# A graph layer in front of a mixture of experts: the first LayerNorm folded into centred weights and a scale, mask columns taken 8 apart, a third row buffer, gates on ScalarE

## What was changed

The input is transposed and projected as it is, without the first LayerNorm's mean and scale: the weights are centred once (each row less its mean), and the node's factor 1/std is applied in the copy of the projection out of PSUM (`wh_copy`). The two attention terms of a node are no longer two more columns of the projection but matmuls of their own (`node_terms`) into a bank of their own, scaled by VectorE (`node_scale`), two batches ahead. The node order within a batch stays as the input has it, so copies of transposed rows are plain, and the mask is taken with its columns 8 apart instead. The row factor of batch b + 1 is begun at the start of batch b instead of in its third and fourth step. The rows for the scatters have three buffers for two. The gates' exponential moves from GpSimd to ScalarE. The weight splits are one to a batch from the third on, for two, and the first mask load is issued before GpSimd's constants.

```diff
+            def center_weights():
+                dve.tensor_reduce(Wmean[:, 0:1], Wg[:, :], AX, ALU.add).then_inc(s_Wsum, 1)
...
+                dve.tensor_scalar(Wc[:, :], Wg[:, :], Wmean[:, 1:2], None, ALU.add).then_inc(s_Wc, 1)
...
             def xn_T(b):
...
-                        i = pe.transpose(o[:, t * P:(t + 1) * P], xn[:, h * TB + t, :], ident[:, :])
+                        i = pe.transpose(o[:, t * P:(t + 1) * P], res[:, b * NT + h * TB + t, :], ident[:, :])
...
+            def node_terms(b):
...
+                    i = pe.matmul(o[:, 2 * t:2 * t + 2], xnT[:, t * P:(t + 1) * P], WTa[:, D:D + 2], start=True, stop=True)
...
-                        i = pe.matmul(o[:, (t % 3) * (D + 2):(t % 3 + 1) * (D + 2)], xnT[:, t * P:(t + 1) * P], WTa[:, :], start=True, stop=True)
+                        i = pe.matmul(o[:, t * P:(t + 1) * P], xnT[:, (g * TB + t) * P:(g * TB + t + 1) * P], WTa[:, 0:D], start=True, stop=True)
...
-                    i = pe.transpose(mT[n % 2][:, t * P:(t + 1) * P], adjm[:, q, t, jt * P:(jt + 1) * P], identb[:, :])
+                    i = pe.transpose(mT[n % 2][:, t * P:(t + 1) * P], adjm[:, q, t, :].rearrange("i (p t) -> i t p", t=NT)[:, jt, :], identb[:, :])
...
+                        i = act.activation(WhA[:, b % 2, g * TB + t, 0:D], o[:, t * P:(t + 1) * P], ACT.Copy, scale=ln1[:, 7, n:n + 1])
...
+            def gate_exp(b):
...
+                act.activation(ed[:, :], dm[:, b, :], ACT.Exp).then_inc(s_ed, 1)
...
-                    act.activation(xnT[:, :].rearrange("d (p t) -> d t p", t=NT)[:, h * TB:(h + 1) * TB, :],
-                                   read_bank("xn", b, h)[:, :].rearrange("d (t p) -> d t p", t=TB), ACT.Copy).then_inc(emptied("xn", b, h), 1)
+                    copy(xnT[:, h * H:(h + 1) * H], read_bank("xn", b, h)[:, :]).then_inc(emptied("xn", b, h), 1)
...
-            SPLITS = [(0, 7)] + [(b, jt) for b in range(1, 5) for jt in (5, 7)]
+            SPLITS = [(0, 5), (0, 7), (1, 4), (1, 7)] + [(b, 6) for b in range(2, 7)]
...
-        xn2 = sb("xn2", [P, 2, NT, RW], F32)
+        xn2 = sb("xn2", [P, 3, NT, RW], F32)
...
                 if b >= 2:
-                    gate_power(b - 2)
-                    scatter(b - 2, 0, NT)
...
+                    scatter(b - 2, 0, TB)
+                    if b + 2 < NB:
+                        load_adj(b + 2)
+                    scatter(b - 2, TB, 2 * NT)
```

More of the change, by code:

```diff
@@ L71, in plan @@
         fills[bank_] += 1
-    plan(("WT",), 5)
-    plan(("Wa",), 6)
-    plan(("bT",), 7)
     plan(("xn", 0, 0), 5)
     plan(("xn", 0, 1), 6)
-    for b in range(-1, NB):
-        if b + 1 < NB:
[L80 to L85, removed]
+    plan(("WT",), 1)
+    plan(("Wa",), 2)
+    plan(("bT",), 3)
+    plan(("ee", 0), 7)
+    plan(("pr", 0, 0), 5)
+    plan(("pr", 0, 1), 6)
+    plan(("mx", 0), 7)
+    plan(("cT", 0), 7)
+    plan(("xn", 1, 0), 5)
+    plan(("xn", 1, 1), 6)
+    plan(("ee", 1), 7)
+    plan(("mx", 1), 7)
+    for b in range(NB):
+        if b + 1 < NB:
+            plan(("pr", b + 1, 0), 5)
+            plan(("pr", b + 1, 1), 6)
             plan(("cT", b + 1), 7)
@@ L89, in gnn_moe_layer @@
             plan(("xn", b + 2, 1), 6)
+        if b >= 2:
+            plan(("rk", b - 2), 7)
         if b >= 1:
-            plan(("x2", b - 1, 0), 7)
-            plan(("x2", b - 1, 1), 5)
-            plan(("lg", b - 1), 6)
+            plan(("x2", b - 1, 0), 5)
+            plan(("x2", b - 1, 1), 6)
+        if b + 2 < NB:
+            plan(("ee", b + 2), 7)
+        if b >= 1:
+            plan(("lg", b - 1), 7)
+        if b + 2 < NB:
+            plan(("mx", b + 2), 5)
     for k in range(K + 2):
@@ L154, in gnn_moe_layer @@
         Wg = sb("Wg", [P, D], F32)
+        Wmean = sb("Wmean", [P, 2], F32)
+        Wc = sb("Wc", [P, D], F32)
         acol = sb("acol", [P, 2], F32)
@@ L247, in gnn_moe_layer @@
         s_tp, s_tpf = sems("s_tp", 8), sems("s_tpf", 8)
-        s_xn = sem("s_xn")
+        s_Wsum, s_Wmean, s_Wc = sem("s_Wsum"), sem("s_Wmean"), sem("s_Wc")
         s_mx, s_diag, s_cM, s_B, s_nB = (sem(n) for n in ("s_mx", "s_diag", "s_cM", "s_B", "s_nB"))
@@ L310, in split_out @@
             def split_out(i):
[L311 to L318, removed]
+                sp.wait_ge(s_wlo, i + 1)
+                sp.dma_start(wsplit[i - 1, :, :, 0:2 * F], wst[:, (i - 1) % 2, :, 0:2 * F].bitcast(F32)).then_inc(s_wst[(i - 1) % 2], 16)
             def row_factor(b):
                 sp.wait_ge(*freed("cT", b))
-                sp.dma_start(crows[b].rearrange("(t j a) -> j t a", t=NT, j=NT), csb[:, :].rearrange("j (t a) -> j t a", t=NT)).then_inc(s_cst, 16)
+                sp.dma_start(crows[b].rearrange("(t p) -> t p", t=NT), csb[:, :]).then_inc(s_cst, 16)
                 sp.wait_ge(s_cst, 16 * (b + 1))
@@ L351, in _ @@
                     sp.dma_start(wsplit[:, :, a, 2 * F:].rearrange("e p w -> p e w"), bw[:, 0:E, a, :]).then_inc(s_bw, 16)
+            row_factor(1)
             raw_weights(1)
[L353 to L358, removed]
+            for b in range(1, NB):
+                if b + 1 < NB:
+                    row_factor(b + 1)
+                if b == 1:
+                    raw_weights(2)
+                    split_out(1)
+                    raw_weights(3)
+                    split_out(2)
+                elif b + 2 <= E:
+                    raw_weights(b + 2)
+                if b >= 2:
+                    split_out(b + 1)
                 store_x2(b - 1)
-                if b < 5:
-                    weights(2 * b - 1)
-            store_x2(NB - 2)
             def load_tile(k):
@@ L463, in load_adj @@
                                    rows[:, k * NT // 2:(k + 1) * NT // 2, :]).then_inc(s_adj[q][k], 16)
+            load_adj(0)
             pool.memset(ident[:, :], 0.0)
@@ L502, in rstd @@
                 half = minus_half[:, 0:L(6).shape[1]]
-                pool.tensor_tensor(L(7), L(6), half, ALU.pow).then_inc(s_pow[k], 1)
-                pool.wait_ge(s_pow[k], n + 1)
-                pool.tensor_tensor(L(3), L(5), L(7), ALU.mult).then_inc(s_rstd[k], 1)
+                if k == 0:
+                    pool.tensor_tensor(L(7), L(6), half, ALU.pow).then_inc(s_rstd[0], 1)
+                else:
+                    pool.tensor_tensor(L(7), L(6), half, ALU.pow).then_inc(s_pow[1], 1)
+                    pool.wait_ge(s_pow[1], n + 1)
+                    pool.tensor_tensor(L(3), L(5), L(7), ALU.mult).then_inc(s_rstd[1], 1)
             def rstd1(group):
@@ L543, in _ @@
             rstd1(3)
+            split_low(0)
             load_adj(2)
             rstd1(4)
+            split_low(1)
             for b in range(1, NB):
                 rstd2(b - 1)
-                if 2 * b - 2 <= E:
-                    split_low(2 * b - 2)
-                if b >= 2:
-                    gate_power(b - 2)
-                    scatter(b - 2, 0, NT)
[L553 to L558, removed]
+                if b == 1:
+                    split_low(2)
+                    load_adj(3)
+                    split_low(3)
+                if b >= 3:
+                    split_low(b + 1)
+                if b >= 2:
+                    scatter(b - 2, 0, TB)
+                    if b + 2 < NB:
+                        load_adj(b + 2)
+                    scatter(b - 2, TB, 2 * NT)
             gate_power(NB - 2)
@@ L587, in _ @@
         def _(pe):
[L588 to L593, removed]
             def xn_T(b):
@@ L597, in xn_T, with parameters @@
                     o = side(pe, "xn", b, h)
-                    pe.wait_ge(s_xn, 2 * b + h + 1 if b else 2)
+                    pe.wait_ge(s_x[b], 16)
                     for t in range(TB):
-                        i = pe.transpose(o[:, t * P:(t + 1) * P], xn[:, h * TB + t, :], ident[:, :])
+                        i = pe.transpose(o[:, t * P:(t + 1) * P], res[:, b * NT + h * TB + t, :], ident[:, :])
                     i.then_inc(filled(("xn", b, h)), 1)
-            def project(b):
[L604 to L608, removed]
-                    o = side(pe, "pr", b, g)
-                    for t in groups_of_3(g):
-                        i = pe.matmul(o[:, (t % 3) * (D + 2):(t % 3 + 1) * (D + 2)], xnT[:, t * P:(t + 1) * P], WTa[:, :], start=True, stop=True)
+            def parameters():
+                pe.wait_ge(s_Wc, 1)
+                pe.transpose(side(pe, "WT")[:, 0:P], Wc[:, :], ident[:, :]).then_inc(filled(("WT",)), 1)
+                pe.matmul(side(pe, "Wa")[:, 0:2], Wc[:, :], acol[:, :], start=True, stop=True).then_inc(filled(("Wa",)), 1)
+                pe.wait_ge(s_brow, 64)
+                pe.transpose(side(pe, "bT")[:, 0:NBR], brow[:, :], ident[0:NBR, 0:NBR]).then_inc(filled(("bT",)), 1)
@@ new lines, in node_terms @@
+            def node_terms(b):
+                o = side(pe, "ee", b)
+                for t in range(NT):
+                    if t % TB == 0:
+                        pe.wait_ge(*freed("xn", b, t // TB))
+                    if b == 0 and t == 0:
```

(146 more changed lines are left out.)

24 lines of the change are left out of this document (4 added, 20 removed).

## The computation

```python
x = x + gnn(layernorm(x), adj, W, a)          # x: 8 batches x 1024 nodes x 128
x = x + ffn(layernorm(x), Wr, W1s, ..., b2p)

def gnn(h, adj_mask, W, a):
    Wh = einsum('bnd,od->bno', h, W)
    e = (Wh @ a[:128])[:, :, None] + (Wh @ a[128:])[:, None, :]
    e = where(e > 0, e, 0.2 * e)
    alpha = softmax(where(adj_mask == 0, -inf, e), axis=-1)   # nan -> 0
    return einsum('bij,bjo->bio', alpha, Wh)

def ffn(x, ...):                               # 8 experts, the 2 best per node, F = 512, and a shared one
    shared = gelu(x @ W1s + b1s) @ W2s + b2s
    topw, topi = top_k(softmax(x @ Wr), 2)     # weights divided by their sum
    return shared + routed(x, topw, topi)
```

## Baseline

| what | before |
|---|---|
| time of the profiled execution | 694.97 us |
| span of the profile | 693.1 us |
| busy PE / PEld / DVE / ACT / POOL | 86 / 72 / 69 / 67 / 56% |
| PE busy in 150 to 175 us / 200 to 225 us | 19.73 / 23.73 us |
| POOL busy in 150 to 175 us / 200 to 225 us | 19.26 / 18.51 us |
| scatters of rows (L528) x128 | 126.1 us, mean 985 ns |
| split on GpSimd (L534) | mean 2358 ns |
| first row factor stored (L322) | 22.11 us |
| first expert product (L708) | 261.42 us |

### Profiler output for the unedited kernel

How to read it: one execution, slowest core, us unless ns; L and a number is a source line. 1 busy time by engine, 2 the same in 40 slices (tenths; PEclk the granted TensorE clock), 3 DMA queues, 4 the chain that set the end, 5 groups by cost and what they waited for, 6 DMA issues and landing times.

```text
span 693.1 us, 12245 instructions
## 1 busy us (share of the span) xinstructions
PE 593.3 (86%) x3772; PEld 496.9 (72%) x3772; DVE 481.4 (69%) x1176; ACT 463.8 (67%) x788; POOL 389.7 (56%) x403
## 2 busy tenths in 40 slices
PE   3688989797889896678896999999999999999875
PEld 3687979787888895556675777777777777777653
DVE  4298576584849787545865667676767677766898
ACT  3758868776764555654575778677768776778662
POOL 5035257787877777711476433555555555657643
PEclk9899999999999999897999999999999999999998
DMA  8698587887957333502557455766676666651687
GB/s 176 205 225 149 131 246 202 262 209 228 238 201 151 118 92 103 187 12 97 178 173 242 168 173 200 232 227 229 227 224 219 218 227 225 230 164 46 260 242 242
DMA packets 51483, 131.29 MB, mean 189 GB/s; under 512 B 11897, under 2 KB 16683, under 8 KB 49371
## 3 DMA queue, kind: packets, MB, share of 16 engines
q1 hardware_dynamic: 40026, 96.67, 42.7%
q0 software_dynamic: 11392, 33.85, 19.9%
HBM read 110.94 MB, written 38.15 MB: 215 GB/s over the span
## 4 chain that ended last, share of the span: by engine, by line
PE 20%; DVE 17%; ACT 9%; issue 7%; DMA 4%; SPq 2%; POOL 1%; DVEq 0%; ACTq 0%
DVE hl L1245 5%; PE bank L708 5%; PE bank L710 5%; PE bank L709 5%; ACT hf L955 4%; PE bank L759 4%; ACT hh L788 3%; DMA wst<-wsplit 3%; DVE adjm L1255 3%; DVE hh L1243 3%; DVE xl L1222 2%; DVE res L1260 1%; POOL xrows L528 1%; DVE res L1265 1%; ACT wraw L968 1%
## 5 line engine op out<-in xcount | busy, mean ns | idle before, releaser
L569 POOL DMA_INDIRECT yrows<-adjm,yslot x156 | 160.2, 1027 | 138.1 <-DVE adjm L1255 99.4
L1245 DVE TENSOR_TENSOR hl<-hf,hh 128x512 fp32r<-128x512 f32 x220 | 161.2, 733 | 109.3 <-ACT hh L788 105.5
L955 ACT ACTIVATE hf<-bank,wst 128x512 f32<-128x512 f32 x156 | 107.3, 688 | 78.7 <-PE bank L710 77.3
L528 POOL DMA_INDIRECT xrows<-xn,sslot x128 | 126.1, 985 | 52.0 <-issue 36.8
L644 PE MATMUL bank<-WhA,PT 128*128 128x129 f32 x1024 | 135.0, 285 | 15.1 <-DVE PT L1042 12.0
L644 PEld LDWEIGHTS bank<-WhA,PT 128*128 128x128 f32 x1024 | 124.0, 197 | 21.3 <-DVE PT L1042 15.6
L1042 DVE SCALAR_TENSOR_TENSOR PT<-R,Bc,bank 128x1024 f32<-128x1024 f32 x64 | 81.0, 1277 | 51.0 <-ACT R L878 38.2
L878 ACT ACTIVATE R<-crow,nBc,Dc 128x1024 f32<-128x1024 f32 x64 | 77.8, 1231 | 31.8 <-DVE PT L1042 28.3
L788 ACT ACTIVATE hh<-hf 128x512 fp32r<-128x512 f32 x118 | 74.6, 632 | 3.7
L955 ACT ACTIVATE hf<-bank,bw 128x512 f32<-128x512 f32 x64 | 43.6, 681 | 38.3 <-PE bank L710 38.2
L708 PE MATMUL bank<-hh,wst 128*128 128x512 f32 x156 | 69.1, 443 | 0.0
(11 more groups left out here) (176 smaller groups left out, 1068.0 us busy)
## 6 DMA issues: line engine op xcount, KB each, us to landing
wst<-wsplit SPq DMA_DIRECT2D x78, 514.0 KB, 4.4
adjm<-in_adj_dram POOLq DMA_DIRECT2D x16, 1024.0 KB, 13.2
xs<-xrows SPq DMA_DIRECT2D x39, 264.0 KB, 4.9
wsplit<-wst SPq DMA_DIRECT2D x8, 1024.0 KB, 11.8
adjm<-yrows SPq DMA_DIRECT2D x16, 512.0 KB, 5.4
res<-in_x_dram SPq DMA_DIRECT2D x8, 512.0 KB, 6.4
crow<-crows SPq DMA_DIRECT2D x8, 512.0 KB, 4.0
xcols<-x2T SPq DMA_DIRECT2D x8, 512.0 KB, 3.2
```

The lines of the kernel that those rows point to most:

```text
L528: pool.indirect_dma_start(xrows, bass.IndirectOffsetOnAxis(ap=sslot[:, q, c, t:t + 1], axis=0), xn2[:, q, t, :], None).then_inc(s_scat[b], 16)
L569: pool.indirect_dma_start(yrows, bass.IndirectOffsetOnAxis(ap=yslot[:, i % NM, t:t + 1], axis=0), ys[:, i % NYS, t, :], None, bounds_check ...
L955: act.activation(hf[:, g % 3, :], hps[g % NC][:, :], ACT.Gelu, bias=bias(k, 0, c)).then_inc(s_hf, 1)
L1245: dve.tensor_tensor(hl[:, c, :], hf[:, g % 3, :], hh[:, c, :].bitcast(F32), ALU.subtract).then_inc(s_hl, 1)
```

## A guess before measuring

GpSimd paced the batches at 32 us; after the change it needs about 26 and TensorE 29 with stalls. Sum: 697 - 10 (batches) - 4 (start) + 6 (strided mask) = 689 us, 8 times in 10 between 676 and 707.

## Measured

New time over old: 1.0087, so slower.

The changed kernel takes 703.03 us (702.49 to 704.8, 4 runs) against 697.11 us before: ratio 1.0087, 95% interval 1.006 to 1.0114. It is slower by about 6 us, where 689 us was forecast. The profiled execution took 702.55 us, with a span of 700.5 us.

What follows compares the result with a forecast made beforehand.

Steps and rivals of the forecast that it cites:

- 4 us gained at the start: Path to the first row factor: normalizing and two strided copies leave, node terms and scaled copies join, about 4 us less.
- 10 in the batches: Graph stage: four batches save about 3 us each, the first two lose about 1 each, 10 us gained.
- 6 lost to the strided mask: Mask read 8 columns apart as TensorE's stationary operand, priced by no row: 0.1 us a step allowed, 6 us in all.
- The first two lose about 1 each: First two batches of the graph stage: each about 1 us slower.
- Four batches then save about 3 us each: Batches after the first two: GpSimd's need falls to about 26 us, TensorE's is 29 with stalls, saving about 3 each.
- The estimate of 29 us for TensorE: TensorE's time a batch: about 26.5 us of work, 29 with stalls like those of the early batches.
- the doubling of the loads, the way to 712 us: Strongest way to a slower end: strided loads double, 0.45 us more in each of 64 steps, 29 us, about 712 us.
- Node terms priced by the logits, 1.9 us: New node-term matmuls on TensorE: the same 128x128 loads as the logits, so 1.9 us added a batch.
- Shifts with it, so that most of the gain reaches the end: Last batch's second normalization waits for GpSimd's tail of scatters, which shifts with the stage; most of the gain arrives.

## Review

### Why the prediction was wrong

**The main cause.** The forecast was 689 us, with 4 us gained at the start, 10 in the batches and 6 lost to the strided mask; measured were 703.03 us, 5.9 us slower than before. The slower end comes from one part of the change that the prediction didn't mention: the first mask load is issued at 1.25 us instead of 5.01, ahead of GpSimd's constants and without the wait for the weights and the attention vector. The 1 KB vector, issued at 1.65 us in either kernel, then lands 15.9 us after its issue instead of 3.0, the weights are centred at 18.07 us, and the first row factor is stored at 29.61 us instead of 22.11. Put back alone, the load gives 691.14 us; moved forward alone in the kernel before, it costs 11 us (708.26 against 697.09). It explains the sign of the result by itself. The step of the prediction that failed is the start: its 4 us of gain held no term for a load that moves ahead of others, and the first weighing began 9.0 us later instead (39.46 us for 30.42). The vector is only the first of the late transfers. The second batch's input lands after 14.9 us instead of 3.5, and VectorE needs it before it scales the first batch's node terms; in the kernel before with the load moved forward alone, VectorE's 9.68 us wait for that input is the one that ends last. No run delayed one of the two without the other.

**The start.** "For about 4 us less" counted instructions leaving and joining a path and took the inputs of that path as given. For the store of the row factor the count was right: with the mask load put back it goes out at 18.48 us, 3.6 us sooner than before. Even so the first weighing starts at 29.63 us for 30.42, 0.8 us sooner. The second batch's node terms (19.48 us, 3.55 us long, where the middle batches need 1.85) and factors now stand before it: ScalarE waits 5.21 us for that batch's maximum and begins the second batch's factors at 25.02 us, and only then the first row of the first. A step had been begun sooner, and with that put ahead of work that was more urgent.

**The first two batches.** "The first two lose about 1 each" is right with the mask load put back, 2.0 us in all, and became 4.2 in the changed kernel (from the first weighing to the third batch: 51.70 us before, 53.74 and 55.93 after). In the changed kernel ScalarE waits there 3.22 us for expert weights and 5.35 us for the second row factor. Changing the order of issue so that the row factor goes ahead of the biases left the time at 703.47 us, so that the order isn't it; what would shorten these waits was not settled.

**The middle batches.** "Four batches then save about 3 us each" holds: 31.9 us before, 28.9 after, 11.8 us in all. The reason given was that GpSimd would be rid of its exponential and the wait for slots behind it, 3.7 us, and of one split, 2.36 us, and so leave the pace to TensorE. The first part of that is worth less than it says: with the gates' exponential alone on ScalarE the old kernel takes 30.6 us a batch, 1.3 us less, and 692.35 us, and GpSimd still waits 1.90 us for its slots. The split and the third buffer were not run apart. The estimate of 29 us for TensorE was the number that counted: it is now busy 96 us of 100.

**The strided mask and the node terms.** The 6 us allowed for mask columns 8 apart were twice too much: 2.9 us over the stage, and the doubling of the loads, the way to 712 us, didn't come. A load takes 148 ns for 100, mostly hidden. The Trainium skill, "SBUF — State Buffer", section "Door 1: The DMA port swizzle", says that accesses that cross to a new 16-byte line pay a penalty. The trace agrees in sign, and sets its price here at 48 ns of a load that mostly overlaps. The Trainium skill gives in the same note 8 bf16 values as how far one can stride for free; this mask's columns are 8 apart, and by the measured 148 ns their loads are not free. Node terms priced by the logits, 1.9 us, were right for the middle batches, 1.85 us each; those of the first two batches took 3.54 and 3.14 us.

**The tail.** "Shifts with it, so that most of the gain reaches the end" failed. From the seventh batch's start to the last second LayerNorm before takes 71.9 us and after 76.6, a loss of 4.7 us. GpSimd works there almost without rest, so its first scatter sets the end: from there the two kernels need the same, 57.6 us before and 57.7 after. The change computes the gates one step after the slots, and the scatters need both: they begin 18.9 us into the seventh batch instead of 14.3. With the mask load put back and the gates one step earlier they begin 15.8 us into it, and the kernel takes 686.56 us, 4.6 us less than with the mask load put back alone; about 3 us of that come from the earlier scatters and the rest from batches of 28.5 us for 28.9. Some 2.3 us of the tail's loss remain there (74.2 us for 71.9) and stay open.

**Near the forecast by luck.** With the mask load put back the kernel takes 691.14 us, close to the 689 forecast, but not for its reasons. The start gave 0.8 us instead of 4 and the tail lost 4.7 us that had no term; the 6 us set aside for the strided mask, whose cost the measured 28.9 us a batch already hold, made up for most of that.

### What to carry to other kernels

A bulk load moved ahead of the small loads can cost more than the wait it removes, even on another engine's queue: before moving one, list which transfers are issued after it starts, long ones too, and what waits for their landing. A semaphore that counts several transfers makes its waiter as late as the last of them; here the centring of the weights needed only one of the two. Parting them would by the trace have given little, about 1.8 us, since the second batch's input was as late: look past the first wait for the next one. And where the pace of a loop passes from one engine to another, the old one can still set the tail, so price the start of its last round separately.

### What the runs showed of the hardware

The size of a transfer said little about its delay beside the mask load, and the moment of its issue more. In the changed kernel the first batch's input (512 KB, issued at 0.73 us) landed after 3.7 us for 3.4, and the 64 KB of weights, issued at 1.19 us, after 3.4 us for 3.0. The 1 KB vector, issued at 1.65 us, landed after 15.9 us for 3.0, 4 KB of router weights, issued at 3.66 us, after 14.8 us for 1.8, and the second batch's input (512 KB, issued at 4.06 us) after 14.9 us for 3.5. These three landed between 17.5 and 19.0 us; the two halves of the mask load, issued from 1.25 us on, needed 11.0 and 15.6 us. The profile's DMA view of the first 18 us of the changed kernel has what was in flight (all packets, then queue, kind: packets, MB, share of 16 engines):

```profile
DMA packets 1203, 3.22 MB, mean 179 GB/s; under 512 B 523, under 2 KB 696, under 8 KB 947
...
q0 software_dynamic: 288, 2.10, 61.3%
q1 hardware_dynamic: 915, 1.12, 20.3%
```

GpSimd's queue q0 moved 2.10 MB in 288 packets, about 7.3 KB each in the mean, and the sync engine's q1 915 packets of some 1.2 KB. By the program each partition of the vector's tile takes one number from either half of it, so that the two numbers of a partition do not lie side by side. The Trainium skill, "DMA: Bandwidth & Descriptors", section "Queues, rings and completion order", says that each DMA engine takes turns between queues packet by packet; a transfer of many short packets would then stand behind a long one at each turn. That its packets are those counted here is not shown. The delay of the vector fits that. The second input is as late with 4 KB side by side for each partition; it was issued behind the short transfers on the same queue, so it doesn't decide. No run here changed the number of packets of the vector or the order on that queue, so it stays a reading.

The issue of a transfer can also be slow: the two stores of the biases took 15.82 us of the sync engine's time right behind six input loads, two of weights and the zero rows, at 36.52 us in the changed kernel. In the kernel before, at 47.80 us and 20 us behind the last of the input and weight loads, they took 1.42 us.
